# Four cross-attention layers on eight cores: scores ahead of the transposes in each step, output products between the halves of the value sums, mask tables in other steps

## Chip, cores and metric

The kernel runs on the 8 cores of one Trainium2 chip, each core with 2 of the 16 sequences; no core talks to another. The metric is the device time of the slowest core, in microseconds (us), as the median of several executions. Below, "profiled execution" is the one execution whose trace is read.

## What is computed

Four cross-attention layers follow each other on the same residual stream x (16, 256, 256), against one context of 77 keys of width 512 for each sequence. Layer 0 has RMS norm, 16 query heads of width 16 and 4 key/value heads. Layers 1 to 3 are alike and hold most of the work:

```python
q = hidden_states @ Wq            # 16 heads of width 64
k = encoder_hidden_states @ Wk
v = encoder_hidden_states @ Wv
logits = einsum('bhqd,bhkd->bhqk', q, k) * 64 ** -0.5
# columns of two token pairs are lowered by 20 where their row mask is 0
col_bias = col_bias.at[:, token_indices_A].set((-20.0 * (1.0 - mask_A))[:, None])
col_bias = col_bias.at[:, token_indices_B].set((-20.0 * (1.0 - mask_B))[:, None])
probs = softmax(logits + col_bias)
out = einsum('bhqk,bhkd->bhqd', probs, v) @ Wo + bo + hidden_states
```

Everything is float32.

## The kernel before

**Steps.** Each layer is cut into 8 steps, k = 0 to 7: sequence b = k // 4, half of the heads m = k // 2 % 2, half of the queries k % 2. A step is 8 heads by 128 queries. This text counts them through all layers, so step 8·l + k: layer 1 is steps 8 to 15, layer 2 is 16 to 23, layer 3 is 24 to 31.

**The work of a step** runs through all engines: the scores on TensorE (`score`), on VectorE their maximum and the difference (`shift`, L814 and L819), the exponential on ScalarE (L724), on VectorE the sum and its reciprocal (`totals`, L826, L828), the product with it on GpSimd (`normalise`, L953 to L956). Two steps later TensorE transposes the probabilities (`turn`, L556; the 13 last keys of all heads apart, in `rest`, L563, at every second step). Four steps later they are multiplied by u, the product of values and output weights (`attend`, L604), which sums over both m into `out_ps`; `result` adds that to x on VectorE.

**Weights.** In between, TensorE makes the keys (`k`), values (`v`) of the context and the queries (`q`), and u = v @ Wo: `u` (L484, two jobs at once, `swapped` 0 and 1) and `u_rest` (L498). `attend` is called with c = 0 and c = 1, the two halves of the output channels, 15 matmuls each.

**Split numbers.** u, the transposed probabilities, Wq and x are each split in a high part, rounded to the fast float format, and a low part, the difference. Three matmuls (high by high, high by low, low by high) take the place of one in float32. For u and the probabilities ScalarE writes the high part (`hi_part`, L692) and after it VectorE the low part (`lo_part`, L796); for Wq and x the low part is GpSimd's (L968, L973). The tiles are `u_hi`, `u_lo`, `pT_hi`, `pT_lo`, `wq_hi`, `wq_lo`, `x_hi`, `x_lo`.

**Banks.** All jobs of TensorE but scores and sums write one of WORK = 3 banks of PSUM (`work`) in turn. `begin` lets a job start only when the job three before it has been read out, which for split results means: the low part is written.

**Order.** One list, ORDER, made by `program_order`, fixes the order of the work on every engine; each engine walks through it and does its share. So a place in that list is a place in the queue of TensorE, ScalarE, VectorE and GpSimd alike. For each step the list holds the scores, the transposes of the step two before (`turns`), the sums of the step four before (`shares`), then the exponential and the normalisation, with weights (`fill`) in front of and behind these two. In the stretch between two steps' norms stand the weights that `fill` gives behind the norm.

**Tables.** For each of layers 1 to 3 VectorE makes the table `key_is` of the lowered columns, in two pieces: `keys_named` (L882, L885, L886) and `keys_suppressed` (L892). They are hung on `scores` entries of the layer before, behind `shift`, at k = 4 and 5.

Of the kernel before, what the change touches and what calls it, by code (L numbers as in the profile page):

```python
# [29 lines left out]
LAYERS = 4  # L30
# [5 lines left out]
CB = B // CORES  # L36
CT, ET, QT = C // P, E // P, SQ // P
# [31 lines left out]
def program_order():  # L69
# [55 lines left out]
    for n in range(LAYERS * STEPS - 3):  # L125
        l, k = divmod(n, STEPS)
        late, before = n - 2, n - 4
        before_norm, after_norm = fill(l, k)
        turns = []
        if 0 <= late < STEPS:  # L130
            turns += [(0, "turn0", (late, g)) for g in range(TURNS)]
        elif 0 <= late < LAYERS * STEPS:
            turns.append((late // STEPS, "turn", late % STEPS))
            if late % QT == QT - 1:
                turns.append((late // STEPS, "rest", late % STEPS // QT))
        scores = [(l, "scores", k)]

        order += scores + turns + parts if l == 0 else turns + parts + scores
        parts = []
        attends = before >= 0 and before % QT == 0  # L140
        lb, s = before // STEPS, before % STEPS // QT
        if attends:
            shares = [(lb, "attend", (s, c)) for c in range(CT)] if lb else [(0, "pv0", s)]

            order += shares
        order += before_norm + [(l, "exp", k), (l, "norm", k)]

        order += after_norm[:2]
        if attends and s % 2:
            if lb == 0:  # L150
                order.append((0, "project0", s // 2))
            order.append((lb, "result", s // 2))
            parts = [(lb, "x_parts", s // 2)]
        order += after_norm[2:]
# [35 lines left out]
def build(nc, keys_in, scaled_in, queries_in, values_in, wkv, wq, wo, masks, tokens, out_dram):  # L190
    with ExitStack() as ctx:
# [579 lines left out]
        def _(dve):  # L771
# [125 lines left out]
            for l, kind, i in ORDER:  # L897
                if kind == "k0":
                    dve.wait_ge(head_rows_set, 1)
                    dve.wait_ge(filled, JOB[l, kind, i] + 1)  # L900
                    spread_keys0(0)
                    spread_keys0(1).then_inc(lo_done, 1)
                elif (l, kind, i) in SECOND:
                    if (kind, i) == ("q0", 0):
                        squares()
                    dve.wait_ge(hi_done, JOB[l, kind, i] + 1)
                    if kind == "k":
                        second_keys(l, i)
                    elif kind == "v":
                        second_values(l, i)  # L910
                    elif kind in ("q0", "q"):
                        second_half(l, kind, i)
                        if (kind, i) == ("q0", 0):
                            mean_squares()
                    else:
                        lo_part(l, kind, i)
                elif kind == "scores":
                    shift(l, i)
                    if l == 0 and i == 1:
                        mask_parted()  # L920
                    elif l == 0 and i == 2:
                        penalties()
                    elif l == 0 and i == 3:
                        tokens_wrapped()
                    elif l + 1 < LAYERS and i == 4:
                        keys_named(l + 1)
                    elif l + 1 < LAYERS and i == 5:
                        keys_suppressed(l + 1)
                elif kind == "norm":
                    totals(l, i)  # L930
                elif kind == "result":
                    result(l, i)
# [164 lines left out]
```

## Time and profile before

| | us |
|---|---|
| median of 3 executions | 240.43 (240.27 to 241.25) |
| profiled execution, its time | 239.88 |
| span of its slowest core (core 3) | 238.2 |
| spans of the eight cores | 236.7 to 238.2 |
| TensorE busy / VectorE / ScalarE / GpSimd (core 3) | 220.7 / 157.6 / 96.5 / 75.1 |

The span runs from the first to the last instruction of a core; the time holds 1.7 us more around it. DVE is VectorE, ACT ScalarE, POOL GpSimd, PE TensorE. A number in square brackets at the end of a row of the timeline is the time for which the engine stood idle before the row, with the instruction that ended it. In the chain of work that ended last each piece starts where the one before released it.

### The profile page before, as it was taken

Reading aid. Unit: us, or ns where it says so; the run is one execution under the profiler, and the core shown is the slowest. Engines: PE = TensorE matmul, PEld = TensorE weight load, DVE = VectorE, ACT = ScalarE, POOL = GpSimd, SP = SyncE. Lnnn points to the kernel's source line nnn. Section 1 sums busy time; section 2 is a strip of 40 time slices with the busy share of each in tenths; the row PEclk is TensorE's granted clock in tenths of the full one; section 3 lists DMA queues with packets and bytes.
Section 4 is the critical chain, followed back from the end, with each engine's and each line's share of the span. In section 5 each row is a group of like instructions: output and inputs, shape, how many; then the busy total and the mean of one; then the engine's idle time right before and its main releaser. Section 6 shows DMA issues by size and latency. Waiting matters only on the chain.

```text
span 238.2 us, 6077 instructions; the slowest of 8 cores (236.7 to 238.2 us)
## 1 busy us (share of the span) xinstructions
PE 220.7 (93%) x2576; PEld 189.6 (80%) x2576; DVE 157.6 (66%) x309; ACT 96.5 (41%) x212; POOL 75.1 (32%) x124
## 2 busy tenths in 40 slices
PE   2999997999889999899999999999999989999794
PEld 1667785888569889699899688996998979896694
DVE  0379898645687557785575766677755869569951
ACT  2425765334534236442333532446224334336340
POOL 6252464230243123832202342354402222222220
PEclk9999999999979999999999999999999999999999
DMA  6991427405400400005137800040223100000101
GB/s 160 285 314 48 179 73 282 160 19 172 184 3 0 179 0 3 3 0 179 23 157 268 263 0 3 3 176 3 66 114 121 58 3 0 4 3 0 47 0 44
DMA packets 3818, 21.42 MB, mean 90 GB/s; under 512 B 452, under 2 KB 976, under 8 KB 1488
## 3 DMA queue, kind: packets, MB, share of 16 engines
q1 hardware_dynamic: 3744, 21.03, 25.9%
q8 instruction: 20, 0.33, 0.5%
q14 instruction: 6, 0.05, 0.1%
q10 hardware_dynamic: 48, 0.01, 0.0%
HBM read 20.52 MB, written 0.52 MB: 88 GB/s over the span
## 4 chain that ended last, share of the span: by engine, by line
PE 68%; DVE 20%; ACT 4%; DMA 3%; issue 2%; POOL 1%; SPq 0%; DVEq 0%; ACTq 0%
PE work L455 17%; PE out_ps L604 17%; PE work L468 15%; PE work L484 5%; PE scores L543 4%; DVE ex L819 3%; DVE top L814 3%; DMA x<-queries_in 3%; DVE total L826 3%; DVE u_lo L796 3%; PE work L556 2%; PE out_ps L617 2%; DVE pT_lo L796 2%; PE scores L538 2%; DVE x L837 2%
## 5 line engine op out<-in xcount | busy, mean ns | idle before, releaser
L953 POOL TENSOR_TENSOR probs<-ex,recip 128x512 f32<-128x512 f32 x24 | 25.4, 1059 | 106.3 <-DVE recip L828 106.3
L455 PE MATMUL work<-k_words,wkv_sb 128*128 128x154 f32 x384 | 55.0, 297 | 0.9 <-DVE u_lo L796 0.5
L455 PEld LDWEIGHTS work<-k_words,wkv_sb 128*128 128x128 f32 x384 | 51.1, 189 | 3.6 <-DVE u_lo L796 0.9
L604 PE MATMUL out_ps<-pT_hi,u_hi 128*128 128x256 f32 x120 | 35.2, 293 | 0.0
L604 PE MATMUL out_ps<-pT_lo,u_hi 128*128 128x256 f32 x120 | 33.9, 282 | 0.0
L604 PE MATMUL out_ps<-pT_hi,u_lo 128*128 128x256 f32 x120 | 33.9, 282 | 0.0
L826 DVE TENSOR_REDUCE total<-ex 128x8 f32<-128x616 f32 x32 | 25.4, 794 | 12.1 <-ACT ex L724 9.2
L724 ACT ACTIVATE ex<-ex 128x616 f32<-128x616 f32 x24 | 17.2, 718 | 29.8 <-DVE ex L819 29.8
L468 PE MATMUL work<-x_hi,wq_hi 128*128 128x256 f32 x96 | 28.5, 296 | 0.6 <-ACT vr L684 0.6
L819 DVE TENSOR_TENSOR ex<-scores,top 128x616 f32<-128x616 f32 x32 | 25.6, 800 | 3.1
L796 DVE TENSOR_TENSOR u_lo<-work,u_hi 128x512 fp32r<-128x512 f32 x30 | 19.3, 678 | 12.3 <-ACT u_hi L692 12.3
L468 PE MATMUL work<-x_lo,wq_hi 128*128 128x256 f32 x96 | 27.1, 282 | 0.0
L468 PE MATMUL work<-x_hi,wq_lo 128*128 128x256 f32 x96 | 27.1, 282 | 0.0
L814 DVE TENSOR_REDUCE top<-scores 128x8 f32<-128x616 f32 x32 | 25.3, 790 | 2.2 <-PE scores L543 1.5
L796 DVE TENSOR_TENSOR pT_lo<-work,pT_hi 128x512 fp32r<-128x512 f32 (+1 forms) x36 | 20.4, 596 | 6.2 <-ACT pT_hi L692 6.1
L604 PEld LDWEIGHTS out_ps<-pT_hi,u_hi 128*128 128x128 f32 x120 | 22.9, 191 | 1.6 <-issue 0.8
L692 ACT CAST u_hi<-work 128x512 fp32r<-128x512 f32 x30 | 16.2, 587 | 16.9 <-PE work L484 16.2
L604 PEld LDWEIGHTS out_ps<-pT_lo,u_hi 128*128 128x128 f32 x120 | 22.9, 191 | 0.0
L604 PEld LDWEIGHTS out_ps<-pT_hi,u_lo 128*128 128x128 f32 x120 | 22.9, 191 | 0.0
L692 ACT CAST pT_hi<-work 128x512 fp32r<-128x512 f32 (+1 forms) x36 | 17.4, 518 | 8.7 <-PE work L556 8.1
L468 PEld LDWEIGHTS work<-x_hi,wq_hi 128*128 128x128 f32 x96 | 18.2, 190 | 3.0 <-issue 2.0
L806 DVE COPY q_sb<-work 128x256 f32<-128x256 f32 x26 | 10.8, 414 | 13.8 <-ACT q_sb L704 12.6
(98 smaller groups left out, 336.8 us busy)
## 6 DMA issues: line engine op xcount, KB each, us to landing
wkv_sb<-wkv SPq DMA_DIRECT2D x12, 1024.0 KB, 6.1
wq_sb<-wq SPq DMA_DIRECT2D x3, 1024.0 KB, 10.3
wo_sb<-wo SPq DMA_DIRECT2D x3, 1024.0 KB, 6.2
x<-queries_in SPq DMA_DIRECT2D x1, 512.0 KB, 7.2
out<-x SPq DMA_DIRECT2D x4, 128.0 KB, 1.9
k_words<-keys_in SPq DMA_DIRECT2D x1, 436.0 KB, 3.9
v_words<-values_in SPq DMA_DIRECT2D x1, 387.0 KB, 8.4
scaled_words<-scaled_in SPq DMA_DIRECT2D x1, 257.0 KB, 5.4
```

Source lines behind the costliest of these rows:

```text
L455: last = nc.tensor.matmul(out[:, j * KEYS:(j + 1) * KEYS], wkv_sb[n % 2][:, e, at:at + P], ctx_sb[:, e, :], start=(e == 0), stop=(e == ET ...
L468: last = nc.tensor.matmul(out[:, t * SQ:(t + 1) * SQ], wp[:, c, j * P:(j + 1) * P], xp[:, c, tokens_of(b)], start=(c == 0 and n == 0), sto ...
L484: last = nc.tensor.matmul(out[swapped][at:at + MAIN, i * C:(i + 1) * C], vt[rows, j, b * SK:b * SK + MAIN], wo_sb[rows, j, :], start=True, ...
L604: last = nc.tensor.matmul(out_ps[:, c, :], up[:, b, m * HT + t, cs], pp[s % 2][:, t, :], start=(m == 0 and c == 0 and t == 0 and i == 0), ...
L692: nc.scalar.copy(dst, src).then_inc(hi_done, 1)
L724: nc.scalar.activation(e, e, ACT.Exp).then_inc(exped, 1)
L796: nc.vector.tensor_tensor(dst, src, hi.bitcast(F32), ALU.subtract).then_inc(lo_done, 1)
L806: nc.vector.tensor_copy(dst, ps).then_inc(lo_done, 1)
L814: nc.vector.tensor_reduce(t, s, AX.X, ALU.max).then_inc(maxed, 1)
L819: nc.vector.tensor_tensor(ex[n % 3][:].rearrange("p (a h n) -> p a h n", a=2, n=SK), s, t.unsqueeze(3).to_broadcast((P, 2, HH // 2, SK)), ...
L826: nc.vector.tensor_reduce(total[n % 2][:], heads(ex[n % 3][:]), AX.X, ALU.add).then_inc(totalled, 1)
L953: nc.gpsimd.tensor_tensor(main, e[:, :, :, 0:MAIN], r.unsqueeze(3).to_broadcast((P, HP, 2, MAIN)), ALU.mult)
```

## The change

Three things are changed, all of them in the order of instructions; none is added or taken away.

1. In layers 1 to 3 the scores of a step stand ahead of the transposes of the step two before and of `x_parts` (the split of the new x). In the steps k = 4 of layers 1 to 3 the first half of the sums (`shares[:1]`, c = 0) goes ahead of the scores too.
2. The `u` jobs that `fill` puts behind the norm of a step with sums go in front of its exponential, between the first half of the sums (c = 0) and the second (c = 1).
3. The tables are hung on k = 5 and 6 in layer 0, and on k = 1 and 2 in layers 1 and 2.

```diff
         scores = [(l, "scores", k)]
 
-        order += scores + turns + parts if l == 0 else turns + parts + scores
-        parts = []
         attends = before >= 0 and before % QT == 0
         lb, s = before // STEPS, before % STEPS // QT
+        shares, between = [], []
         if attends:
             shares = [(lb, "attend", (s, c)) for c in range(CT)] if lb else [(0, "pv0", s)]
-
-            order += shares
-        order += before_norm + [(l, "exp", k), (l, "norm", k)]
+            between = [job for job in after_norm if job[1] == "u"]
+            after_norm = [job for job in after_norm if job[1] != "u"]
+        if k == QT * CB and lb > 0:
+            order += shares[:1] + scores + turns + parts
+        else:
+            order += scores + turns + parts + shares[:1]
+        parts = []
+        order += between + shares[1:] + before_norm + [(l, "exp", k), (l, "norm", k)]
...
-                    elif l + 1 < LAYERS and i == 4:
+                    elif l + 1 < LAYERS and i == (5 if l == 0 else 1):
                         keys_named(l + 1)
-                    elif l + 1 < LAYERS and i == 5:
+                    elif l + 1 < LAYERS and i == (6 if l == 0 else 2):
                         keys_suppressed(l + 1)
```

The lines of the changed kernel are four higher behind the first hunk (L796 becomes L800). The last steps of layer 3 (steps 29 to 31), which `last_steps` writes out, stay as they are.

VectorE, steps 9 to 11 (from the maximum of step 9 on). Before:

```order
L814 TENSOR_REDUCE top<-scores 128x8
L819 TENSOR_TENSOR ex<-scores,top 128x616
L826 TENSOR_REDUCE total<-ex 128x8
L828 RECIPROCAL recip<-total 128x8
L796 TENSOR_TENSOR u_lo<-work,u_hi 128x2x256
L796 TENSOR_TENSOR pT_lo<-work,pT_hi 128x4x128
```

With the change:

```order
L818 TENSOR_REDUCE top<-scores 128x8
L823 TENSOR_TENSOR ex<-scores,top 128x616
L886 TENSOR_TENSOR is_token<-keyno,tokf 128x308
L889 TENSOR_TENSOR is_either<-is_token 128x154
L890 TENSOR_SCALAR is_either<-is_either,row_kind 128x77
L830 TENSOR_REDUCE total<-ex 128x8
L832 RECIPROCAL recip<-total 128x8
L800 TENSOR_TENSOR u_lo<-work,u_hi 128x2x256
L818 TENSOR_REDUCE top<-scores 128x8
L823 TENSOR_TENSOR ex<-scores,top 128x616
L896 TENSOR_TENSOR key_is<-is_either 128x308
L800 TENSOR_TENSOR pT_lo<-work,pT_hi 128x4x128
```

The low part of step 8's transposed probabilities (the last row of both) now comes behind the maximum and difference of step 10 and behind four instructions of layer 2's table.

TensorE, steps 10 and 11. Before:

```order
L498 MATMUL work<-wo_sb,vr 32x256 x8
L556 MATMUL work<-ident,probs 128x128 x4
L538 MATMUL scores<-key_is,penalty 64x308 x4
L543 MATMUL scores<-kt,q_sb 64x77 x16
L584 MATMUL work<-pT_1,v_pad 32x256 x8
L484 MATMUL work<-wo_sb,vt 64x256 x8
L617 MATMUL out_ps<-o,v_words 128x256 x4
```

With the change:

```order
L502 MATMUL work<-wo_sb,vr 32x256 x8
L542 MATMUL scores<-key_is,penalty 64x308 x4
L547 MATMUL scores<-kt,q_sb 64x77 x16
L560 MATMUL work<-ident,probs 128x128 x4
L588 MATMUL work<-pT_1,v_pad 32x256 x8
L488 MATMUL work<-wo_sb,vt 64x256 x8
L621 MATMUL out_ps<-o,v_words 128x256 x4
```

The scores of step 10 pass the transposes of step 8; `u` stays where it was, three banks behind `u_rest` and those transposes.

VectorE at the change from step 14 to step 15 (layer 1, k = 6 and 7). Before:

```order
L826 TENSOR_REDUCE total<-ex 128x8
L828 RECIPROCAL recip<-total 128x8
L796 TENSOR_TENSOR u_lo<-work,u_hi 128x2x256 x2
L837 SCALAR_TENSOR_TENSOR x<-out_ps,v_words,x 128x256 x2
L796 TENSOR_TENSOR u_lo<-work,u_hi 128x2x256
L796 TENSOR_TENSOR pT_lo<-work,pT_hi 128x4x128
L796 TENSOR_TENSOR pT_lo<-work,pT_hi 128x256
L814 TENSOR_REDUCE top<-scores 128x8
L819 TENSOR_TENSOR ex<-scores,top 128x616
```

With the change:

```order
L800 TENSOR_TENSOR u_lo<-work,u_hi 128x2x256 x2
L830 TENSOR_REDUCE total<-ex 128x8
L832 RECIPROCAL recip<-total 128x8
L800 TENSOR_TENSOR u_lo<-work,u_hi 128x2x256
L841 SCALAR_TENSOR_TENSOR x<-out_ps,v_words,x 128x256 x2
L818 TENSOR_REDUCE top<-scores 128x8
L823 TENSOR_TENSOR ex<-scores,top 128x616
L800 TENSOR_TENSOR pT_lo<-work,pT_hi 128x4x128
L800 TENSOR_TENSOR pT_lo<-work,pT_hi 128x256
```

The two low parts of u go ahead of the sum of step 14, the result behind the low part of `u_rest`, and the two low parts of the probabilities behind the maximum and difference of step 15.

## Rows read from the trace of the kernel before

**Rows 1.** The page's row of busy time by engine, core 3: us (share), instructions.

```profile
PE 220.7 (93%) x2576; PEld 189.6 (80%) x2576; DVE 157.6 (66%) x309; ACT 96.5 (41%) x212; POOL 75.1 (32%) x124
```

**Rows 2.** Span and mean granted clock of core 0, from the view of all cores.

```profile
core 0: 237.9 us, clock 1.000
```

**Rows 3.** TensorE's waits on core 3: total us, times, longest.

```profile
PE work L484 <- DVE pT_lo L796: 3.1, 2, 1.7
PE work L556 <- DVE u_lo L796: 1.5, 3, 0.7
PE scores L538 <- DVE q_sb L806: 1.2, 3, 0.5
PE work L584 <- DVE vr L786: 1.2, 1, 1.2
PE work L563 <- DVE u_lo L796: 0.8, 1, 0.8
...
PE work L455 <- DVE u_lo L796: 0.5, 3, 0.2
```

**Rows 4.** Timeline of core 0, steps 4 to 6 of layer 0 (start, length, engine).

```profile
30.10 2.23 DVE L882 TENSOR_TENSOR is_token<-keyno,tokf 128x308 f32<-128x308 f32 x1
...
35.31 2.35 POOL L968 TENSOR_TENSOR wq_lo<-wq_sb,wq_hi 128x1024 fp32r<-128x1024 f32 x1
35.77 2.23 DVE L892 TENSOR_TENSOR key_is<-is_either 128x308 bf16<-128x308 f32 x1
...
39.61 1.07 PE L584 MATMUL work<-pT,v_pad 77*32 77x256 f32 x16 [1.21 <-DVE vr L786]
```

**Rows 5.** Timeline of core 3, the table instructions of layer 2.

```profile
145.15 0.47 DVE L882 TENSOR_TENSOR is_token<-keyno,tokf 128x308 f32<-128x308 f32 x1
145.65 0.32 DVE L885 TENSOR_TENSOR is_either<-is_token 128x154 f32<-128x154 f32 x1
```

**Rows 6.** Timeline of core 0, steps 9 to 12.

```profile
61.81 0.80 DVE L814 TENSOR_REDUCE top<-scores 128x8 f32<-128x616 f32 x1 [0.87 <-PE scores L543]
62.71 0.80 DVE L819 TENSOR_TENSOR ex<-scores,top 128x616 f32<-128x616 f32 x1
64.29 0.80 DVE L826 TENSOR_REDUCE total<-ex 128x8 f32<-128x616 f32 x1 [0.78 <-ACT ex L724]
...
65.24 0.64 DVE L796 TENSOR_TENSOR u_lo<-work,u_hi 128x512 fp32r<-128x512 f32 x1
65.80 0.68 DVE L796 TENSOR_TENSOR pT_lo<-work,pT_hi 128x512 fp32r<-128x512 f32 x1
...
66.58 1.09 PE L484 MATMUL work<-wo_sb,vt 64*64 64x256 f32 x16 [1.48 <-DVE pT_lo L796]
...
71.67 4.47 PE L455 MATMUL work<-k_words,wkv_sb 128*128 128x154 f32 x32
```

**Rows 7.** Core 3 in stretches of 2 us: busy time of each engine, granted clock, DMA.

```profile
66.00:68.00 2.00, 1.86 (x17) 1.05 (x18) 1.55 (x3) 0.31 (x1) 0.49 (x3) 0.64 0.03 8
68.00:70.00 2.00, 2.00 (x6) 1.55 (x6) 1.53 (x4) 1.36 (x3) 0.45 (x1) 0.50 0.00 0
```

**Rows 8.** The chain that ended last, core 3 (start, us, what), steps 18 to 28.

```profile
127.03 0.44 PE work L556 x4
...
132.03 1.03 PE work L484 x16
...
135.00 0.78 DVE x L837 x2
...
138.80 2.88 PE work L468 x24
...
193.92 1.03 PE work L484 x16
...
199.87 3.04 PE work L468 x24
```

**Rows 9.** The page's group of ScalarE's high parts of u: busy, mean ns | idle before.

```profile
L692 ACT CAST u_hi<-work 128x512 fp32r<-128x512 f32 x30 | 16.2, 587 | 16.9 <-PE work L484 16.2
```

## Prediction

> **What bounds the kernel now.** I read the page first: TensorE is busy for 220.7 of 238.2 us [rows 1], VectorE comes next with 157.6, so the kernel can only gain where TensorE stands still. TensorE's waits say where that is [rows 3]. Behind the loads at the start every one of them is for VectorE: a bank of PSUM not yet read out, or queries not yet copied. All that the change could take away lies in these rows: 1.48 us ahead of the first `u` of layer 1 (the longer of the two L484 waits, 1.7, is in the last steps, which are not touched), 1.5 us ahead of transposes, 0.5 ahead of keys, 0.8 ahead of step 27's small transposes, two waits of 0.48 ahead of scores (the third stands in step 30, untouched) and 1.2 us in layer 0 (L584). That is some 6.5 us. The cores differ by when their inputs land, and by the clock: cores 2 and 3 ran a stretch at half clock, core 0 did not [rows 2, 7]. Times below are core 0's where not said otherwise.
>
> **Tables of layer 0.** `is_token` and `key_is` take 2.23 us each in steps 4 and 5 and 0.47 in layer 2 [rows 4, 5]. Both times GpSimd runs a `wq_lo` of 2.35 us: it starts 0.46 us ahead of `key_is` (35.31 against 35.77), and `key_is` ends at 38.00, 0.34 us behind its end. So VectorE is held until GpSimd is done. Now step 4 has no table and `is_token` falls in step 5, `key_is` in step 6. Step 4 gets rid of 2.23 us and the two small ones, so all that follows on VectorE comes earlier; but GpSimd's second `wq_lo` also comes earlier (it waits for the normalisation of step 4, which ends near 33.5), about 33.75 to 36.1, and VectorE reaches `is_token` near 34.8. It is held again, until 36.45, and the two small ones follow to 37.15. The sum of step 5, its reciprocal and the copies of the values then let L584 go at 38.73 instead of 39.61: **gain 0.88** of the 1.21. `key_is` in step 6 lies where VectorE waits for the exponential and costs nothing; if that cover were gone, 0.47.
> The Trainium skill (SBUF — State Buffer, Who interferes with whom) says that the two engines' shared port pair goes to whoever issues first and that the other blocks fully. The durations above agree; by the same rule an `is_token` that issues ahead of `wq_lo` would not be held at all, and the sum would gain the whole 1.21.
>
> **Scores of steps 12 and 20.** They waited 0.48 us each for the copy of the last queries [rows 3]. Now 15 matmuls of the sums lie between. **Gain 0.96**, and in step 28 nothing, since `u_rest` was there already.
>
> **`u` between the halves (steps 14/15, 18/19, 22/23, 26/27).** Before, `u` stood behind both halves, and the transposes and keys behind it waited for its low parts. On core 3, step 18/19, from the start of `u` to that of the queries is 138.80 - 132.03 = 6.77 us, and without the 1.03 of `u` itself 5.74 [rows 8]. Now the second half of the sums covers `u`'s two splits. What is late next is the transposes' low part: it is now behind the maximum and difference of VectorE, and the queries (three banks on) wait for it. From the end of the sums: `u_rest` 1.0 and its high part 0.59 [rows 9] give 1.7; its low part 0.6 more; the result 0.78 [rows 8], to 3.14; maximum 0.90 and difference 0.72 [rows 6], to 4.76; low part until TensorE goes on 0.78 (66.58 - 65.80) [rows 6]: 5.54. So **0.2 gained** in steps 19 and 23; 0.46 in step 15, where the wait was 0.26 longer [rows 3]. Step 27 has no `u_rest`: before 199.87 - 193.92 - 1.03 = 4.92 [rows 8]; now the sum's reciprocal is done at 0.95, result 1.74, then 1.62 and 0.78: 4.14. **0.78 gained.** Together 1.64. In steps 12, 16, 20, 24 and 28 `u` waited for nothing and still doesn't: its banks were read out three jobs ago.
>
> **Steps 9 to 11, the loss.** Here `u` needs the banks of `u_rest` and of step 8's transposes, and no sums lie between. Before, VectorE split both in a row and TensorE waited 1.48 us until 66.58 [rows 6]. Now: the scores of step 9 pass the transposes, so the maximum starts 0.87 earlier, at 60.94; difference at 61.84, done for the next at 62.56; the three table instructions of layer 2 (0.47, 0.32 and a smaller one [rows 5], some 1.15 with their starts) lead to 63.7, where the exponential is done since 63.4; sum and reciprocal 0.95, to 64.65; low part of `u_rest`, to 65.21; maximum and difference of step 10, 1.62, to 66.83; `key_is` 0.5, to 67.33; then the low part, and `u` starts at **68.10**, 1.52 late. TensorE has been through with all else since 65.0 (the idle time is now 3.1 us). From there to the keys TensorE needs 4.61 (71.67 - 66.58 less a wait of 0.48 that core 0 has in there), so 72.7; the second key job needs the bank of step 9's transposes, whose low part is behind `u`'s, the sum, the result and step 11's maximum and difference: near 74.96. Before it started at 71.67 + 2.2 = 73.87 [rows 6]. **Loss 1.1.** Neither the normalisation nor x's split is late there.
>
> **Step 17, a new wait.** The tables of layer 3 stand behind step 17's difference, ahead of step 15's low part. TensorE has the two transposes and one value job, 0.66 + 2.2, before it needs that bank; VectorE 0.14 + 1.62 + 1.15 + 0.78 = 3.7 [rows 5, 6, 8] (a transpose job of four is 0.44 in the last). **Loss 0.8.** In step 25, without tables, it is 2.54 against 2.86, no wait. The same table work is gone from steps 12, 13, 20 and 21, where it was covered: nothing.
>
> **Last steps.** Step 29 loses its `u`, step 28 has it; the scores of step 30 come some 0.1 us earlier by my replay: gain 0.1. The wait of 1.67 ahead of the last `u` stays. The loads of Wo are let go earlier and had 16 us of room.
>
> **Sum at full clock:** -0.88 - 0.96 - 1.64 + 1.1 + 0.8 - 0.1 = **-1.7 us** on core 0.
>
> **The clock.** On core 3 the granted clock fell to 0.50 (1.2 instead of 2.4 GHz) behind the wait of 1.48 us and stayed for some 3.4 us [rows 7]. From there to the scores of step 12 that core took 0.93 us more than core 0. The new wait is twice as long, so I expect the fall on more cores, core 0 among them. The cost lies between 0.3 (half of the slow stretch falls in the idle time and some of the rest in VectorE's lead at the keys) and 0.95 (as on core 3). The Trainium skill (TensorE: Matmul & The Clock Gate, Part 1) says that the clock is given by how busy the array has been of late; this speaks against the change, and the two clocks of rows 7 agree with it. Core 3, which had the fall before, keeps all of the 1.7. The slowest core then is core 0 (or 1): 237.9 - 1.7 + 0.3 to 0.95, so 236.5 to 237.15 against 238.2. I take **-1.4 us**, the middle. The profiled execution at 239.88 would become 238.5; the median shown is 0.55 higher, so I forecast a median of **239.0 us**.
>
> **Rivals.**
> *The clock holds, or `is_token` gets ahead of `wq_lo`.* For it: six of eight cores kept their clock through 1.48 us. Against: the wait is 3.1 us now. At full clock core 0 ends at 236.2, 2.0 less than 238.2, which is a median of 238.4; with the port 0.3 less, 238.1 us.
> *The gain is eaten by waits of the same kind.* Each low part of the transposes is now 1.6 us later; in steps 13, 21 and 25 I find 0.3 us of room, and ScalarE's `wq_hi` of 1 us stands ahead in two of them. If these and the four joints at the queries are each 0.2 to 0.3 later than replayed, 1.4 us are gone: 240.4, no change.
> *VectorE becomes the bound of layer 1's start.* If the half clock falls fully on `u` and the projection (1.6 us), and the result, the softmax of step 11 and the keys come as late in turn, and the value job of steps 17 and 25 waits as well (0.8 and 0.5), the loss is 1.4 us more than above and the joints give nothing (1.6): 239.0 + 3.0 = 242.0. It decides from 1.2 us of such delay beyond zero gain. Against: VectorE catches up in step 12, where it idled.
> *The order doesn't change what waits.* Excluded: the lists above show the moves.
>
> **How the numbers follow.** A measurement of this kernel can tell 0.5% from no change, 1.2 us, so the border lies at 239.2. Chances: forecast 0.45, clock or port better 0.22, eaten 0.24, slower bound 0.09. The forecast's own range is 238.6 to 239.6, two thirds of it below the border; so faster 0.52, the same 0.41, slower 0.07. The range takes in the better case and the eaten one and leaves out the slower: 237.9 to 240.5.
>
> **What would show it.** Right: no wait ahead of scores in steps 12 and 20; one wait of 3 us ahead of the first `u` of layer 1; waits of some 0.8 ahead of a value job (step 17) and ahead of the queries of layers 2 and 3; `is_token` at 1.6 us or more in step 5, `key_is` at 0.47; L584's wait near 0.3 to 0.6. Wrong: several waits at joints where I have none, or a half clock that lasts through several steps.

## The result: 0.7% slower

The changed kernel took 241.57 and 242.13 us, the kernel before 240.35 (median of four); the ratio is **1.0071**, with a 95% interval of 1.0042 to 1.0100, so some 1.7 us are lost where 1.4 were to be gained. (Two more executions, in which cores of one die ran at a far lower clock, are left out, as such executions of every kernel below are.) 241.57 us is the profiled one. Its spans and clocks:

```profile
core 0: 238.9 us, clock 0.986
core 1: 239.5 us, clock 0.993
core 2: 239.9 us, clock 0.986
core 3: 238.1 us, clock 0.993
...
core 6: 238.6 us, clock 0.986
core 7: 238.5 us, clock 0.992
```

Cores 4 and 5 are at 0.992. No core has a clock of 1.000 any more, as core 0 had before [rows 2]. The page, core 2, the row of busy time and two of the slices:

```profile
PE 221.4 (92%) x2576; PEld 189.9 (79%) x2576; DVE 154.8 (65%) x309; ACT 95.9 (40%) x212; POOL 75.0 (31%) x124
...
PE   0999998999779999989989989999899999999794
...
PEclk9999999999958999999999999999999999999999
```

VectorE is busy for 2.8 us less than before [rows 1], 2.3 of them because the tables of layer 0 are held for less time; TensorE for 0.7 more. The granted clock dips to 5 and 8 tenths in the two slices that hold the first `u` of layer 1 and what follows it. TensorE's waits on core 2 (total us, times, longest), to set beside [rows 3]:

```profile
PE work L488 <- DVE pT_lo L800: 4.5, 2, 2.9
PE work L472 <- DVE pT_lo L800: 2.5, 4, 0.6
PE work L588 <- DVE vr L790: 0.8, 1, 0.8
PE work L459 <- DVE pT_lo L800: 0.7, 1, 0.7
...
PE scores L542 <- DVE q_sb L810: 0.3, 1, 0.3
```

The waits ahead of transposes (1.5) are gone, those ahead of scores fell from 1.2 to 0.3, L588's (L584 before) from 1.2 to 0.8. In their place stand one of 2.9 ahead of the first `u`, 0.6 ahead of four query jobs, and 0.7 ahead of a value job. Timeline of core 0 around the first `u` of layer 1:

```profile
63.29 0.79 DVE L818 TENSOR_REDUCE top<-scores 128x8 f32<-128x616 f32 x1
64.19 0.80 DVE L823 TENSOR_TENSOR ex<-scores,top 128x616 f32<-128x616 f32 x1
64.90 0.47 DVE L896 TENSOR_TENSOR key_is<-is_either 128x308 bf16<-128x308 f32 x1
65.41 0.69 DVE L800 TENSOR_TENSOR pT_lo<-work,pT_hi 128x512 fp32r<-128x512 f32 x1
...
66.20 1.98 PE L488 MATMUL work<-wo_sb,vt 64*64 64x256 f32 x16 [2.86 <-DVE pT_lo L800]
...
68.11 3.78 PE L621 MATMUL out_ps<-o,v_words 128*128 128x256 f32 x8
```

The low part that lets `u` go now stands behind a maximum, a difference and `key_is`. After 2.86 us of standing still, `u` takes 1.98 us where it took 1.09 [rows 6], and layer 0's last projection 3.78. The same core in stretches of 2 us (busy time of PE, PEld, DVE, ACT and POOL, then the granted clock):

```profile
64.00:66.00 2.00, 0.00 (x0) 0.00 (x0) 1.86 (x4) 0.00 (x0) 0.42 (x2) 0.93 0.00 0
66.00:68.00 2.00, 1.80 (x16) 0.88 (x16) 0.10 (x1) 0.00 (x0) 0.00 (x0) 0.50 0.03 8
68.00:70.00 2.00, 2.00 (x9) 1.52 (x6) 1.17 (x2) 1.69 (x3) 0.00 (x0) 0.50 0.00 0
70.00:72.00 2.00, 2.00 (x9) 1.16 (x11) 1.09 (x4) 0.00 (x0) 0.87 (x1) 0.50 0.00 0
72.00:74.00 2.00, 2.00 (x45) 1.89 (x42) 1.49 (x3) 0.36 (x1) 0.66 (x3) 0.86 0.00 0
```

From the five rows it was at 1.2 GHz for 6.8 us in all (2 us times twice what is missing to 1.00, summed), nearly all under matmuls. On core 3 before it was 3.4 us by the same reckoning with [rows 7]. So it is on core 5 after, whose mean over the same 6 us is 0.72:

```profile
66.00:72.00 6.00, 4.84 (x40) 3.18 (x44) 3.20 (x7) 1.69 (x3) 0.00 (x0) 0.72 0.01 3
```

The other new waits, on core 2: ahead of the queries in step 15 (they need the bank of step 13's transposes), and of a value job in step 17, with VectorE's queue ahead of the latter.

```profile
106.19 0.39 PE L472 MATMUL work<-x_hi,wq_hi 128*128 128x256 f32 x1 [0.62 <-DVE pT_lo L800]
...
121.35 0.80 DVE L818 TENSOR_REDUCE top<-scores 128x8 f32<-128x616 f32 x1
122.25 0.80 DVE L823 TENSOR_TENSOR ex<-scores,top 128x616 f32<-128x616 f32 x1
122.97 0.47 DVE L886 TENSOR_TENSOR is_token<-keyno,tokf 128x308 f32<-128x308 f32 x1
...
124.12 1.02 DVE L800 TENSOR_TENSOR pT_lo<-work,pT_hi 128x512 fp32r<-128x512 f32 x2
...
124.86 0.40 PE L459 MATMUL work<-k_words,wkv_sb 128*128 128x154 f32 x1 [0.69 <-DVE pT_lo L800]
```

**Where the time went.** I took the start of the same TensorE job in both traces; the difference, from one such job to the next, is what each stretch gained or lost. Core 0's first matmul starts 0.38 us earlier than before, and by the scores of step 2, behind the arrival of the inputs, all its jobs stand 1.3 us earlier (1.34 is taken off below). So its span shows 1.0 us where its work takes 2.45 more. "The queries of step 12" are the query job that stands in step 11 and that step 12 needs.

```
stretch, core 0                        predicted             measured, us
loads to L588 (step 6)                   -0.88                 -0.74
to u_rest, last job of step 9             0                    +0.31
to the queries of step 12      +1.1, clock +0.3 to +0.95       +3.65
steps 12 to 28 and the last steps        -1.9                  -0.77
sum                                   -1.4 to -0.75            +2.45
```

The third stretch, from `u_rest`, the last job of step 9, to the queries of step 12, is the same to 0.1 us on every core in one of a few lengths:

```
kernel                        us, cores
before                        14.21 on six, 15.15 on cores 2 and 3
changed                       16.40 to 16.49 on five, 17.86 on cores 0, 2 and 6
changed, wait filled (below)  15.25 on all eight
before, wait filled (below)   14.21 on all eight
```

"Wait filled" are two experiments below, in which TensorE has matmuls to do in the wait ahead of `u` and no core falls to half clock. So the order itself costs 1.04 us there, and the clock 1.2 us on five cores, where the slow stretch is as long as core 3's was, and 2.6 on three, where it is twice as long; the slowest core is one of the three.

### The profile page after: what moved, and what is told of

It is laid out like the page before. It is cut to its first block, busy times and chain, and to the rows that moved or that the text cites. A ratio compares the mean times of both kernels' runs of the same rounds, so it can differ in the third digit from the quotient of the medians.

```text
span 239.9 us, 6077 instructions; the slowest of 8 cores (238.1 to 239.9 us)
## 1 busy us (share of the span) xinstructions
PE 221.4 (92%) x2576; PEld 189.9 (79%) x2576; DVE 154.8 (65%) x309; ACT 95.9 (40%) x212; POOL 75.0 (31%) x124
## 4 chain that ended last, share of the span: by engine, by line
PE 73%; DVE 19%; ACT 2%; DMA 2%; issue 2%; POOL 1%; DVEq 0%; ACTq 0%
PE out_ps L608 17%; PE work L459 15%; PE work L472 15%; PE work L488 5%; PE work L560 4%; PE scores L547 3%; DVE top L818 3%; DVE ex L823 3%; DVE pT_lo L800 3%; PE out_ps L621 2%; PE work L502 2%; DVE total L830 2%; DMA k_words<-keys_in 2%; DVE x L841 2%; PE work L577 2%
## 5 line engine op out<-in xcount | busy, mean ns | idle before, releaser
L608 PE MATMUL out_ps<-pT_hi,u_hi 128*128 128x256 f32 x120 | 35.9, 299 | 0.0
L472 PE MATMUL work<-x_hi,wq_hi 128*128 128x256 f32 x96 | 27.9, 290 | 3.0 <-DVE pT_lo L800 2.5
L800 DVE TENSOR_TENSOR u_lo<-work,u_hi 128x512 fp32r<-128x512 f32 x30 | 19.4, 683 | 13.9 <-ACT u_hi L696 13.9
L800 DVE TENSOR_TENSOR pT_lo<-work,pT_hi 128x512 fp32r<-128x512 f32 (+1 forms) x36 | 20.3, 593 | 1.5 <-ACT pT_hi L696 1.4
L708 ACT COPY q_sb<-work 128x256 f32<-128x256 f32 x24 | 9.0, 373 | 30.6 <-PE work L472 30.6
```

Source lines behind the costliest of these rows:

```text
L472: last = nc.tensor.matmul(out[:, t * SQ:(t + 1) * SQ], wp[:, c, j * P:(j + 1) * P], xp[:, c, tokens_of(b)], start=(c == 0 and n == 0), sto ...
L608: last = nc.tensor.matmul(out_ps[:, c, :], up[:, b, m * HT + t, cs], pp[s % 2][:, t, :], start=(m == 0 and c == 0 and t == 0 and i == 0), ...
L800: nc.vector.tensor_tensor(dst, src, hi.bitcast(F32), ALU.subtract).then_inc(lo_done, 1)
```

## The experiments

All ratios are to the kernel before on the same chip, with a 95% interval. 0.5% can be told from no change. The runs fell on several chips, so that ratios are compared with one another only through the kernel before. In the expectations e1 is the run with layer 0's tables alone, e5 the one with `u` between the halves alone, e7 scores first alone and e8 the version put together.

**The tables of layer 0 alone.** On the kernel before (old order):

```diff
-                    elif l + 1 < LAYERS and i == 4:
+                    elif l + 1 < LAYERS and i == (5 if l == 0 else 4):
                         keys_named(l + 1)
-                    elif l + 1 < LAYERS and i == 5:
+                    elif l + 1 < LAYERS and i == (6 if l == 0 else 5):
```

> The order of before; only layer 0's tables are hung on k = 5 and 6. All theories: is_token held to about 1.66 us in step 5, key_is 0.47, L584's wait 1.21 -> 0.84 us and what follows 0.74 us earlier on every core: ratio 0.997 (239.6). If it is 1.000 the gain of layer 0 is given back at the next joint.

0.9931 (0.9907 to 0.9954), 1.6 us from two executions, where 0.997 was expected. By the starts of the same TensorE jobs, counted from the scores of step 2, cores 0 to 5 of its profiled execution gain 0.75 to 0.78 us up to L584's job in step 6, as expected, and keep them: four of them end 0.73 to 0.87 us earlier. Cores 2 and 3 end 1.74 earlier, because the fall to half clock that cost them 0.94 in the kernel before did not come on any of the six. So 0.76 us are the tables; the rest can be that fall, which comes on some cores in some executions, but two executions don't show it. It is no loss, so this part is not where the change fails.

**The new order alone.** The changed kernel with all tables where they were:

```diff
-                    elif l + 1 < LAYERS and i == (5 if l == 0 else 1):
+                    elif l + 1 < LAYERS and i == 4:
...
-                    elif l + 1 < LAYERS and i == (6 if l == 0 else 2):
+                    elif l + 1 < LAYERS and i == 5:
```

> The new order of scores, transposes, sums and u, with all tables where they were before. Clock theory (the long wait ahead of the first u of layer 1 brings the half clock onto the projection on every core): the wait is 2.1 instead of 2.86 us, step 17 has no wait (0.7 us), layer 0's 0.74 us are not gained; half clock still on most cores: about +0.9 us against before (ratio 1.004). Rival (the new order itself is slower in every step, since the sums are cut in two): as slow as the change or more, +1.7 us or more (1.007 to 1.010). Rival (the place of the tables is the whole loss): -0.5 us or better (0.998).

1.0085 (1.0056 to 1.0114). The order by itself loses, and by more than the expected 1.004. The first `u` waits 2.1 us instead of 2.9, since no table stands ahead of its low part, but the tables now sit behind step 21's difference, and 1.2 us are lost ahead of a key job there, which the expectation did not have. Clocks are 0.984 to 0.993 on all cores. The number is the one that the rival of cut sums gave; `u` between the halves alone, below, cuts them as well and gains.

**The change with the tables of layers 2 and 3 late.**

```diff
-                    elif l + 1 < LAYERS and i == (5 if l == 0 else 1):
+                    elif l + 1 < LAYERS and i == (5 if l == 0 else 4):
...
-                    elif l + 1 < LAYERS and i == (6 if l == 0 else 2):
+                    elif l + 1 < LAYERS and i == (6 if l == 0 else 5):
```

> The change, but the tables of layers 2 and 3 back on k = 4 and 5. Clock theory: wait ahead of the first u 2.1 us, half clock for one stretch on most cores, no wait in step 17: +0.2 us (1.001), from -0.8 (clock holds on the slowest core) to +0.6. Cut-sums rival: +1.0 us or more. Tables rival: -1.2 us or better.

1.0033 (1.0019 to 1.0048), 0.4% better than the change and 0.2% worse than expected: it trades 2.9 and 0.7 us of waits for 2.1, 1.2 and 0.4, of which the expectation had only the first. In this order the tables cost somewhere in both places tried.

**The clock, by itself.** The changed kernel, with TensorE kept busy ahead of the first `u`:

```diff
+                if (l, b, m) == (1, 0, 0):
+                    pe.wait_ge(x_new, 1)
+                    for _ in range(6):
+                        nc.tensor.matmul(out_ps[:, 0, :], ident[:], wo0_sb[:, 0, :], start=True, stop=True)
```

> The change, with six float32 matmuls (128x256, into the bank of the sums, which is free there; nothing reads them) ahead of the first u of layer 1, where TensorE waited 2.86 us. Clock theory: no core shows the half clock at 65 to 75 us, the projection takes 1.9 instead of 3.8 us, the slowest core gets 2.0 us or more back: -0.4 us against before (0.998). Cut-sums rival and tables rival: the wait is only painted over, +1.0 us or more (1.004 to 1.007).

0.9959 (0.9936 to 0.9982). `u` and the projection, core 0:

```profile
64.01 2.86 PE L482 MATMUL out_ps<-v_words,ident 128*128 128x256 f32 x12
66.94 1.09 PE L492 MATMUL work<-wo_sb,vt 64*64 64x256 f32 x16
67.97 1.99 PE L625 MATMUL out_ps<-o,v_words 128*128 128x256 f32 x8
...
71.39 4.76 PE L459 MATMUL work<-k_words,wkv_sb 128*128 128x154 f32 x32
```

Only idle time was filled, and 1.1% or 2.7 us came back; every core's clock is 0.998 or more in the profiled execution. So the half clock costs the change more than its whole loss. The last row holds two key jobs. From the start of the first to that of the queries it is 4.50 us here and 4.10 in the change on core 0: at full clock the second key job waits 0.4 us for the low part of step 9's transposes, as the prediction had it. On core 0 of the change, at half clock, TensorE comes too late to wait there.

**The same on the kernel before**, with `for _ in range(3):`, that is three such matmuls in its wait of 1.48 us.

> The kernel before with three float32 matmuls (128x256, into the free bank of the sums, read by nothing) in the 1.48 us wait ahead of the first u of layer 1. Clock theory: no core shows a half clock at 65 to 72 us; the cores that had it before get 0.9 us back, the slowest core of all up to 0.5: ratio 0.997 to 1.000. Rival (filling a wait with work costs VectorE or TensorE time): 1.002 or more.

0.9971 (0.9949 to 0.9992): 0.7 us, the fall on cores 2 and 3, whose third stretch is 0.94 us shorter; on the other six it is the same. With both filled, the change stands at 0.9959 against 0.9971. At full clock the change is thus worth -0.1%, some 0.3 us, and the clock it adds costs 2.7 - 0.7 = 2.0 us. That is the result: -0.3 + 2.0 = +1.7, the -0.3 and the 2.7 to within 0.7 and 0.9 us by the intervals.

**Scores first alone.** The order of before with the scores ahead of the transposes, sums whole, `u` behind them; layer 0's tables moved. Against the changed kernel:

```diff
-            between = [job for job in after_norm if job[1] == "u"]
-            after_norm = [job for job in after_norm if job[1] != "u"]
-        if k == QT * CB and lb > 0:
-            order += shares[:1] + scores + turns + parts
-        else:
-            order += scores + turns + parts + shares[:1]
+        order += scores + turns + parts + shares[:1]
```

and the tables as in the run with them late.

> The order of before with scores ahead of the transposes in layers 1 to 3 alone: sums whole, u behind them, tables at k = 4 and 5 but layer 0's at 5 and 6. Theory (scores first alone is a loss): a longer wait (2.1 us) ahead of the first u with the half clock on most cores, 1.2 us in step 21 or 22, the waits ahead of scores 0.48 or more, queries of steps 16, 20, 24 no earlier: ratio 1.003 to 1.009. Rival (u between the halves is what loses): 0.995 or less.

1.0138 (1.0068 to 1.0207), the worst, and above the expected 1.003 to 1.009. Around the first `u`, core 0:

```profile
64.10 0.79 DVE L813 TENSOR_REDUCE top<-scores 128x8 f32<-128x616 f32 x1
64.99 0.80 DVE L818 TENSOR_TENSOR ex<-scores,top 128x616 f32<-128x616 f32 x1
65.71 0.68 DVE L795 TENSOR_TENSOR pT_lo<-work,pT_hi 128x512 fp32r<-128x512 f32 x1
...
66.49 1.33 PE L483 MATMUL work<-wo_sb,vt 64*64 64x256 f32 x16 [2.06 <-DVE pT_lo L795]
67.75 3.40 PE L616 MATMUL out_ps<-o,v_words 128*128 128x256 f32 x8
```

**The same with five matmuls in the wait** (`for _ in range(5):`).

> The order of e7 (scores first, sums whole, u behind them) with five float32 matmuls in the long wait ahead of the first u, read by nothing. Splits e7's loss of 3.3 us: clock theory: 1.4 to 2.3 us of it come back, ratio 1.004 to 1.008, and what stays is waits on low parts (0.78 us ahead of keys, 1.2 in step 22, 0.92 ahead of scores). Rival (all of e7's loss is waits): 1.012 or more.

1.0069 (1.0043 to 1.0094), clocks 0.997 or more. By the two ratios half of the 1.4% was the clock, though their intervals leave that wide; on core 0 the third stretch went from 15.69 to 14.28 us. The other half is waits: 2.5 us ahead of four key or value jobs, 2.1 ahead of three scores, 1.2 ahead of a key job in step 21.

**`u` between the halves alone.** The change with the scores back behind the transposes, and the tables late:

```diff
-        if k == QT * CB and lb > 0:
-            order += shares[:1] + scores + turns + parts
-        else:
+        if l == 0:
             order += scores + turns + parts + shares[:1]
+        elif k == QT * CB:
+            order += shares[:1] + turns + parts + scores
+        else:
+            order += turns + parts + scores + shares[:1]
```

> The change with its scores back behind the transposes in layers 1 to 3 (u still between the halves of the sums, the first half ahead of transposes and scores at k = 4), layer 0's tables at k = 5 and 6, the others at 4 and 5. Theory (two parts of the change work against each other: u between the halves takes waits away, scores ahead of the transposes puts the transposes' low parts late and makes new ones): no wait ahead of the queries of steps 16, 20, 24 and 28 beyond 0.3 us, none ahead of scores but step 30's, 1.48 us ahead of the first u as before; against before -0.74 (layer 0) - 0.96 - 1.35 - 0.9 + 0.5 (pieces of the cut sums) = -3.4 us, ratio 0.986. Rival (cutting the sums costs as much as it saves): no better than e1, 0.993 or more.

**0.9794** (0.9747 to 0.9841), more than the expected 0.986. Around the first `u`, core 0:

```profile
65.05 0.64 DVE L802 TENSOR_TENSOR u_lo<-work,u_hi 128x512 fp32r<-128x512 f32 x1
65.61 0.68 DVE L802 TENSOR_TENSOR pT_lo<-work,pT_hi 128x512 fp32r<-128x512 f32 x1
66.21 0.79 DVE L820 TENSOR_REDUCE top<-scores 128x8 f32<-128x616 f32 x1
...
66.39 1.09 PE L490 MATMUL work<-wo_sb,vt 64*64 64x256 f32 x16 [1.48 <-DVE pT_lo L802]
67.41 1.99 PE L623 MATMUL out_ps<-o,v_words 128*128 128x256 f32 x8
```

Set beside the run with scores first: `u` starts at nearly the same time (66.39, 66.49), but there `u_rest` had started 0.49 us earlier (60.98 against 61.47), so what scores first had won was lost again. TensorE stood for 2.06 us in one piece instead of 1.48, and `u` and the projection took 1.6 us more (1.33 + 3.40 against 1.09 + 1.99).

**The change with only the scores put back** (the same edit, tables as in the change).

> The change with one thing undone: in layers 1 to 3 the scores stand behind the transposes and x_parts again; u between the halves, the first half ahead at k = 4 and all tables as in the change. Theory (scores first is what loses): the transposes' low part is written at once, so the wait ahead of the first u is 1.5 to 1.8 us, none in step 17 and none of the 0.62 us waits on pT_lo ahead of the queries (0.4 us on x_lo instead): ratio 0.979 to 0.983, as e5. Rival (the tables at k = 1 and 2 cost by themselves): 0.986 or more.

0.9848 (0.9791 to 0.9905), missing its expectation by a little: the wait ahead of the first `u` is 1.76 us (longer than 1.48), and the clock fell on five cores. So the scores' place alone is worth 2.2% (1.0071 to 0.9848), and tables at k = 1 and 2 cost 0.5% against k = 4 and 5 in this order, within the two intervals' reach. Core 2:

```profile
65.09 1.19 PE L490 MATMUL work<-wo_sb,vt 64*64 64x256 f32 x16 [1.76 <-DVE pT_lo L802]
66.21 3.54 PE L623 MATMUL out_ps<-o,v_words 128*128 128x256 f32 x8
```

**The projection as the filling.** The change, with layer 0's last projection ahead of the first `u` instead of behind it:

```diff
+        if n == STEPS + 2:
+            order.append((0, "project0", 1))
...
-            if lb == 0:
+            if lb == 0 and s == 1:
                 order.append((0, "project0", s // 2))
```

> The change, but layer 0's last projection stands ahead of the first u of layer 1, so that 1.75 us of work that must be done anyway fill the long wait. Clock theory: the wait is 1.1 us, no half clock on most cores, the projection takes 1.9 us; 1.7 us of waiting and 1.5 to 2.3 us of slow work gone: ratio 0.991 to 0.995. Rival (VectorE bounds this stretch anyway, the time comes back ahead of the transposes of step 11 or of the keys): 1.003 to 1.007.

0.9978 (0.9957 to 0.9999): useful work fills most of the wait and the clock holds, but only part of the expected gain comes, and the mechanism is the expectation's rival. The second key job now waits for VectorE:

```profile
70.22 2.37 PE L461 MATMUL work<-k_words,wkv_sb 128*128 128x154 f32 x16 [0.16 <-DVE u_lo L802]
73.99 2.24 PE L461 MATMUL work<-k_words,wkv_sb 128*128 128x154 f32 x15 [1.40 <-DVE pT_lo L802]
```

The projection no longer lies between `u` and the keys, so TensorE asks for the bank 2 us sooner. The third stretch takes 15.25 us on core 0, as with the wait filled, and in both the low part that the second key job needs starts 12.41 us behind `u_rest` (73.25 - 60.84, and 73.05 - 60.64). So at full clock VectorE is the bound of layer 1's start in this order, and moving TensorE's work about gives back the clock's loss, not the 1.04.

**A version put together from these.** Transposes first; `u` between the halves only in steps 14, 18, 22 and 26, with the result ahead of `u_rest`; in steps 12 and 20 the first half ahead of the transposes; the projection ahead of the first `u`, and that ahead of its exponential; step 11's scores between its transposes; tables late. Its core, against the kernel before (`...` marks what is left out):

```diff
...
+            if lb and s % 2:
+                between = [job for job in after_norm if job[1] == "u"]
+                after_norm = [job for job in after_norm if job[1] != "u"]
+        if l == 0:
+            order += scores + turns + parts + shares
+        elif k == QT * CB and l < LAYERS - 1:
+            order += shares[:1] + turns + parts + scores + shares[1:]
+        elif n == STEPS + 3:
+            order += turns[:1] + scores + turns[1:] + parts
+        else:
+            order += turns + parts + scores + shares[:1] + between + shares[1:]
+        parts = []
+        if n == STEPS + 2:
+            order.append((0, "project0", 1))
+            order += after_norm
+            after_norm = []
         order += before_norm + [(l, "exp", k), (l, "norm", k)]
+        if attends and s % 2 and lb:
+            order.append((lb, "result", s // 2))
+            parts = [(lb, "x_parts", s // 2)]
+            attends = False
...
```

> Chosen parts of the change on the order of before: scores behind the transposes; the first half of the sums ahead of transposes and scores only at k = 4 of layers 1 and 2; u between the halves only in the steps before a result (14, 18, 22, 26), the result ahead of u_rest; the projection ahead of the first u, which stands ahead of its exponential, and step 11's scores between its transposes; tables at 5 and 6 in layer 0, 4 and 5 after. Theory: first u waits 0.3 to 0.5 us, no half clock, no wait ahead of the queries of layers 2 and 3 over 0.2 us: -5.5 us, ratio 0.977 (0.972 to 0.984). Rival (the waits move on to the next joint): 0.988 or more.

**0.9774** (0.9731 to 0.9817), 234.90 us: the fastest, 5.4 us below the kernel before, though the interval is not apart from that of `u` between the halves alone. Core 0's waits behind the loads:

```profile
PE work L501 <- DVE pT_lo L813: 1.7, 1, 1.7
PE work L601 <- DVE vr L803: 0.8, 1, 0.8
```

**Two more steps from there.** Layer 0's `is_token` in step 3, and in the last steps the result behind the small transposes:

```diff
-        + u(0) + step("u_rest", 1) + step("attend", (1, 1)) + step("result", 0)
-        + step("scores", 7) + step("turn", 5) + step("rest", 2) + step("exp", 7) + step("norm", 7)
+        + u(0) + step("u_rest", 1) + step("attend", (1, 1))
+        + step("scores", 7) + step("turn", 5) + step("rest", 2) + step("result", 0) + step("exp", 7) + step("norm", 7)
...
                         tokens_wrapped()
+                        keys_named(l + 1)
-                    elif l + 1 < LAYERS and i == (5 if l == 0 else 4):
+                    elif 0 < l < LAYERS - 1 and i == 4:
```

> e8 with two more moves: layer 0's is_token at k = 3, where GpSimd is idle, key_is at k = 6 as in the change, and in the last steps the result of sequence 0 behind the low parts of step 29's transposes. Theory: is_token 0.47 us and L584's wait gone (0.8 us), the wait of 1.67 us ahead of the last u down to 0.9 or less: ratio 0.970 to 0.973 (e8: 0.977). Rival (both joints wait for something else too): 0.975 or more.

0.9768 (0.9713 to 0.9824), no better: a miss. The two steps work against each other. `is_token` of layer 0 takes 0.47 us there, the wait behind it fell from 0.8 to 0.2, and core 0 keeps 0.59 us of that up to the queries in step 29. But from there to the end TensorE takes 24.30 us in the version before on every core, and here 24.67 on five and 25.93 to 25.95 on cores 0, 5 and 6, where the clock falls: the moved result loses 0.37, and 1.6 with the clock. The wait of 1.7 ahead of the last `u` stayed, since its low part is held by something else:

```profile
216.58 0.80 DVE L831 TENSOR_REDUCE top<-scores 128x8 f32<-128x616 f32 x1 [1.01 <-PE scores L560]
...
217.48 0.80 DVE L836 TENSOR_TENSOR ex<-scores,top 128x616 f32<-128x616 f32 x1
218.20 1.01 DVE L813 TENSOR_TENSOR pT_lo<-work,pT_hi 128x512 fp32r<-128x512 f32 x2
```

VectorE has itself waited 1.01 us for the scores of the last step; the result was never on that path.

## Why the prediction was wrong

**The failed step is the clock.** I saw that the fall would come on more cores, and priced it at 0.3 to 0.95 us from core 3 before. It came on all eight, at 1.2 us on five and 2.6 on three, of which the slowest core is one. Of core 3's 3.4 us at half clock I made the length of every such stretch, and of its cost the upper bound. On the slowest cores it lasts 6.8 us, so that `u` and the projection lie in it whole, with 0.9 and 1.8 us more. Doubling the two at full clock (1.09 in [rows 6], and 1.99 in the trace) and the scores behind them (0.3 more) gives 3.0 us; the 2.6 are this less the 0.4 that the second key job waits only at full clock. Only the slowest rival had the fall on `u` and the projection whole, and put it at 1.6.

**The sum at full clock was too good by 1.4.** By the two filled runs it is -0.3 instead of -1.7, to within some 0.7 us by their intervals; by core 0's stretches, with 1.04 for the third, -0.74 + 0.31 + 1.04 - 0.77 = -0.16. Its terms, on core 0:
- Tables of layer 0: `is_token` 1.66, `key_is` 0.47, L588's wait 0.84 for 0.33 predicted. -0.74 for -0.88. `is_token` at 33.47 was held until 35.13; `wq_lo` ran 32.43 to 34.79:

```profile
32.43 2.36 POOL L972 TENSOR_TENSOR wq_lo<-wq_sb,wq_hi 128x1024 fp32r<-128x1024 f32 x1
...
33.47 1.66 DVE L886 TENSOR_TENSOR is_token<-keyno,tokf 128x308 f32<-128x308 f32 x1
...
37.53 1.07 PE L588 MATMUL work<-pT,v_pad 77*32 77x256 f32 x16 [0.84 <-DVE vr L790]
```

  `is_token` ends 0.34 us behind the end of `wq_lo`, just as in [rows 4]. The Trainium skill (SBUF — State Buffer, Who interferes with whom) has it as an exclusive lock on the port pair that the two engines share, and the trace agrees.
- Steps 7 to 9, costed at nothing, lost 0.31, some 0.15 in each of steps 8 and 9, and no wait shows there. It lies in what follows what on TensorE: from the start of a query or value job to that of the next job it is 0.10 more when scores follow than when transposes do (3.07 against 2.98, 2.20 against 2.10), and from step 8's eight transposes it is 1.03 to the value products and 0.97 to scores. Why the engine takes longer so isn't shown.
- Steps 9 to 11: the wait ahead of `u` is 2.86 us for 3.1, at the place and for the reason given; the loss at full clock 1.04 for 1.1, with the wait of the second key job that was forecast.
- Scores of steps 12 and 20: no wait, 0.51 gained at each for 0.48. `u` between the halves: 0.37 in step 15 for 0.46, 0.10 in step 23 for 0.2, 0.62 in step 27 for 0.78. Steps 17 to 19 together lose 0.85 for 0.6: the wait is 0.69 for 0.8, but by the starts the value jobs of step 17 take 7.35 us and 6.40 in the version with the tables late, so it costs 0.95. Step 28 loses 0.37 for nothing.
- Together steps 12 to 28 and the last steps gain 0.77 for 1.9, and two things stand behind that. The first is a misreading: for steps 18 and 19 I took the start of the queries from the chain [rows 8], 138.80. In the chain a piece starts where the one before it ended, and jobs overlap. The same job in the timeline of core 3:

```profile
131.96 1.09 PE L484 MATMUL work<-wo_sb,vt 64*64 64x256 f32 x16
...
138.53 0.38 PE L468 MATMUL work<-x_hi,wq_hi 128*128 128x256 f32 x1
```

  That is 6.57 and not 6.77 us, 5.55 without `u`, where I had 5.74. The 5.54 forecast for the changed kernel came out at 5.49 (99.73 to 105.22 on core 0), so 0.19 of the gain forecast at each of steps 15, 19 and 23 was never there.
- The second I had not counted: **cutting a sum in two costs TensorE.** A whole sum of 30 matmuls takes 3.77 to 3.79 us from its first start to the next job's; the halves around a `u` take 1.97 and 1.99, so 0.18 more. Over the nine sums that were whole before, it is 1.1 us. This is not the net cost, since scores ahead of the transposes gives part of it back at the joints: from a value job of step 13 to `u_rest`, the same jobs and no wait, it is 8.37 us against 8.33. At the four sums where no wait comes between (steps 14, 16, 22 and 24) such a stretch is 0.04 to 0.07 us longer, and 0.38 at step 28. That the shortfall is also 1.1 is chance.

**The chances.** I gave the range 237.9 to 240.5, and a chance of 0.07 to slower by over 0.5%; it came out at 1.0071 times 240.35, 242.1. The rival with 242.0 had the right time, by luck, with half its mechanism: on three cores the half clock fell fully on `u` and the projection, but there VectorE did not become the bound (it is that at full clock alone), and the joints did gain. What I held against it, that VectorE catches up in step 12, says nothing about TensorE's clock.

**The weighing of parts.** I summed the change as one. Its parts have opposite signs: `u` between the halves, the first half ahead and layer 0's tables gain 2.1% together, the tables at k = 1 and 2 give back some 0.5, and scores ahead of transposes loses 2.2% on top. In the old order the low part of the transposes is read out ahead of the maximum, so its bank comes free early; scores first makes that same maximum ready earlier and puts it ahead. VectorE does the same work in either order. What changes is which of its results TensorE needs next.

The 2.1% can be split by the starts of the same jobs on core 0, which had no fall in the kernel before nor in the run with `u` between the halves alone: 4.6 us in all, of them 0.77 up to `u_rest` (layer 0's tables), 0.7 from there to the queries of step 12, 1.7 at the scores of steps 12 and 20 with the first half ahead, and 1.4 in the other steps, nearly all of it in steps 14 to 15 and 26 to 27.

## What to carry to other kernels

Where an in-order engine frees the banks that TensorE needs next, moving a producer earlier also moves its reader ahead of that release; price it by the longest single wait that results, not by the sum of waits. In this kernel a wait of some 2 us on a busy TensorE cost twice, by itself and by the half clock on what came behind, on seven or eight of the eight cores; so take matmuls behind such a wait at doubled duration, and put independent ones into it (layer 0's projection did) if the engine that frees the banks leaves room. Test the parts of a reordering one by one: here one part lost all that the others gained.

## What the runs showed of the hardware

- How many of the eight cores of a profiled execution fall to half clock behind the wait ahead of layer 1's first `u` goes with its length: at 1.48 us two in the kernel before and none with the tables of layer 0 alone (of cores 0 to 5) or with `u` between the halves alone; at 1.76 five; at 2.06 seven or all eight; at 2.86 all eight. With matmuls in the wait none did. In the changed kernel what the fall costs has two sizes for the same instructions, 1.2 and 2.6 us, and which of the two a core gets I can't tell beforehand. The Trainium skill (TensorE: Matmul & The Clock Gate, Part 1) tabulates two states of the clock, idle at 1.2 and busy at 2.4 GHz, set by how busy the array has been recently; the stretches at 0.50 and 1.00 agree.
- The last steps have the same: behind the wait of 1.7 us ahead of the last `u`, core 0 of the last experiment, one of three cores, had a granted clock of 0.58 from 220 to 223 us and a mean of 0.993, while behind a wait as long the version without the two further steps kept 1.000 on that core.
- Halves of a sum with a `u` between them take 0.18 us longer than the whole (1.97 and 1.99 against 3.78), which no wait in the trace shows; a half with queries right ahead of it or right behind it takes 1.87 to 1.90 in the changed kernel, and in steps 12 and 20, where both are such, the cut costs nothing.
